# A transformer block on eight cores: row halves taken straight from PSUM, and the clamp ahead of the exponential moved to GpSimd

## The diff under test

The f32 buffer `h32` for turned rows is gone. ScalarE makes the high half in f16 directly from PSUM for each of the eight groups, and VectorE makes the low half from PSUM and the high half, in one instruction. The turned bank is given back after the low half rather than after the f32 copy. GpSimd's seven subtractions and VectorE's eight casts and one subtraction are gone. The clamp min(x, 0) of all ten units is now a GpSimd instruction right behind the add of the same unit; before, VectorE made it for units 0 to 4, and ScalarE took a Relu with a negative sign for units 5 to 9. The places of the steps in the lists of VectorE and ScalarE stay.

```diff
@@ gpsimd
             def add_rope(u):
...
                 nc.gpsimd.tensor_tensor(pairs(rot[:, u % 2]), pairs(rot[:, u % 2]), pairs(neg[:, u % 2])[:, :, ::-1], ALU.add)\
                   .then_inc(rope_added, 1)
-
-            def norm_low(k):
-
-                pool.wait_ge(n1_hi_made, k + 1)
-                nc.gpsimd.tensor_tensor(n1_lo[:, ORDER[k]], h32[:, k % 2], n1_hi[:, ORDER[k]], ALU.subtract).then_inc(n1_lo_made, 1)
+                pool.wait_ge(rope_added, u + 1)
+                nc.gpsimd.tensor_scalar(neg[:, u % 2], rot[:, u % 2], 0.0, None, ALU.min).then_inc(below_zero, 1)
@@ gpsimd's list: norm_low(1) to norm_low(7) go
@@ scalar
-            def copy_rows(k):
+            def rows_high(k):
 
                 act.wait_ge(n1_turned, k + 1)
-                if k >= 2:
-                    act.wait_ge(*rows_split(k - 2))
-                nc.scalar.activation(h32[:, k % 2], by_chunk(turn_bank["n", k]), ACT.Copy, scale=S_N).then_inc(h32_made, 1)
+                nc.scalar.activation(n1_hi[:, ORDER[k]], by_chunk(turn_bank["n", k]), ACT.Copy, scale=S_N).then_inc(n1_hi_made, 1)
 
             def exp(u):
 
-                if u < CUT_UNITS:
-                    act.wait_ge(below_zero, u + 1)
-                    nc.scalar.activation(neg[:, u % 2], neg[:, u % 2], ACT.Exp).then_inc(exp_made, 1)
-                else:
-                    act.wait_ge(rope_added, u + 1)
-                    nc.scalar.activation(neg[:, u % 2], rot[:, u % 2], ACT.Relu, scale=-1.0).then_inc(minus_below_zero, 1)
-                    act.wait_ge(minus_below_zero, u - CUT_UNITS + 1)
-                    nc.scalar.activation(neg[:, u % 2], neg[:, u % 2], ACT.Exp, scale=-1.0).then_inc(exp_made, 1)
+                act.wait_ge(below_zero, u + 1)
+                nc.scalar.activation(neg[:, u % 2], neg[:, u % 2], ACT.Exp).then_inc(exp_made, 1)
@@ vector
-            def norm_high(k):
-
-                dve.wait_ge(h32_made, k + 1)
-                nc.vector.tensor_copy(n1_hi[:, ORDER[k]], h32[:, k % 2]).then_inc(n1_hi_made, 1)
-                if k == 0:
-                    dve.wait_ge(n1_hi_made, 1)
-                    nc.vector.tensor_tensor(n1_lo[:, ORDER[0]], h32[:, 0], n1_hi[:, ORDER[0]], ALU.subtract).then_inc(n1_lo_first, 1)
+            def rows_low(k):
+
+                dve.wait_ge(n1_hi_made, k + 1)
+                nc.vector.scalar_tensor_tensor(n1_lo[:, ORDER[k]], by_chunk(turn_bank["n", k]), S_N, n1_hi[:, ORDER[k]], ALU.mult,
+                                               ALU.subtract).then_inc(n1_lo_made, 1)
...
-            def cut_above(u):
-
-                dve.wait_ge(rope_added, u + 1)
-                nc.vector.tensor_scalar(neg[:, u % 2], rot[:, u % 2], 0.0, None, ALU.min).then_inc(below_zero, 1)
@@ vector's list: norm_high(k) becomes rows_low(k) in place, cut_above(0) to cut_above(4) go
@@ tensor, turn_free; likewise in turn_queries and turn_output
-                    pe.wait_ge(*((h32_made, m + 1) if kind == "n" else (q_copied, m + 1)))
+                    pe.wait_ge(*((n1_lo_made, m + 1) if kind == "n" else (q_copied, m + 1)))
```

More of the change, by code:

```diff
@@ L40 @@
 UP_GATE_CUTS = 2 * CUTS // 3
-CUT_UNITS = 5
 BIAS_ROWS = 128
@@ L192, in block_kernel @@
         w3_cut = [(by_rows if n >= UP_GATE_CUTS else by_experts)(w3, n) for n in range(CUTS)]
-        h32 = o[:].rearrange("p i s d -> p i (s d)").rearrange("p i (c t) -> p i c t", c=DC)
         bank = [ctx.enter_context(nc.psum_tensor(f"bank{i}", [P, 512], F32)) for i in range(8)]
@@ L241, in block_kernel @@
             sem(f"ln1_{n}") for n in ("stats", "mean_var", "var_eps", "rstd", "neg_mean", "offset", "normalised")]
[L242 to L245, removed]
+        n1_turned, n1_hi_made, n1_lo_made = [sem(n) for n in ("n1_turned", "n1_hi_made", "n1_lo_made")]
+        projected, rope_multiplied, rope_added, below_zero, exp_made, elu_made = [
+            sem(n) for n in ("projected", "rope_multiplied", "rope_added", "below_zero", "exp_made", "elu_made")]
         pre_summed, pre_masked = sem("pre_summed"), sem("pre_masked")
@@ L265, in block_kernel @@
         batch_tiles = lambda n: slice(TILES * BATCHES[n][0], TILES * (BATCHES[n][-1] + 1))
-        rows_split = lambda k: (n1_lo_made, k) if k else (n1_lo_first, 1)
+        rows_split = lambda k: (n1_lo_made, k + 1)
         turns = [("n", 0), ("n", 1)]
@@ L408, in _ @@
             norm_factors(2)
-            norm_low(1)
             norm_factors(3)
-            norm_low(2)
             add_rope(0)
             add_rope(1)
-            norm_low(3)
-            norm_low(4)
             add_rope(2)
@@ L418, in _ @@
             norm_factors(4)
-            norm_low(5)
             add_rope(4)
             add_rope(5)
-            norm_low(6)
-            norm_low(7)
             add_rope(6)
@@ L597, in _ @@
             normalise(0)
-            copy_rows(0)
+            rows_high(0)
             normalise(1)
@@ L601, in _ @@
             value_weights_high()
-            copy_rows(1)
+            rows_high(1)
             bias_high(0)
@@ L605, in _ @@
             other_weights_high(0)
-            copy_rows(2)
+            rows_high(2)
             other_weights_high(1)
@@ L613, in _ @@
             exp(0)
-            copy_rows(3)
-            copy_rows(4)
+            rows_high(3)
+            rows_high(4)
             sign(0)
@@ L622, in _ @@
             values(2)
-            copy_rows(5)
+            rows_high(5)
             sum_abs(1)
@@ L630, in _ @@
             normalise(7)
-            copy_rows(6)
+            rows_high(6)
             sign(2)
@@ L635, in _ @@
             exp(4)
-            copy_rows(7)
+            rows_high(7)
             exp(5)
@@ L964, in _ @@
             modulation(0)
-            norm_high(0)
+            rows_low(0)
             tile_stats(2)
@@ L975, in _ @@
             bias_low(0)
-            norm_high(1)
+            rows_low(1)
             tile_stats(5)
             mean_var(3)
-            norm_high(2)
+            rows_low(2)
             other_weights_low(0)
@@ L984, in _ @@
             rotate(1)
-            cut_above(0)
             add_bias(1)
@@ L988, in _ @@
             elu_one(0)
-            cut_above(1)
-            norm_high(3)
-            norm_high(4)
+            rows_low(3)
+            rows_low(4)
             tile_stats(7)
@@ L997, in _ @@
             mean_var(4)
-            cut_above(2)
-            cut_above(3)
             second_modulation(0)
             elu_one(2)
-            norm_high(5)
+            rows_low(5)
             elu_one(3)
@@ L1005, in _ @@
             rotate(5)
-            norm_high(6)
+            rows_low(6)
             scales(0)
-            cut_above(4)
             gate_signs()
             elu_one(4)
-            norm_high(7)
+            rows_low(7)
             rotate(6)
@@ L1238, in turn_queries @@
                 else:
-                    pe.wait_ge(h32_made, GROUPS)
+                    pe.wait_ge(n1_lo_made, GROUPS)
                     pe.wait_ge(q_copied, 1)
```

## What the kernel has to compute

```python
h = _layernorm(x) * (1 + ca) + sa
q, k, v = heads(h @ Wq.T + bq), heads(h @ Wk.T + bk), heads(h @ Wv.T + bv)
g = sigmoid(heads(h @ Wg.T + bg))
q = elu(apply_rope(q)) + 1.0
k = elu(apply_rope(k)) + 1.0
# chunk by chunk of 64 tokens
S = S + einsum('bhtd,bhte->bhde', ki, vi); Z = Z + ki.sum(axis=2)
out = gi * einsum('bhtd,bhde->bhte', qi, S) / (einsum('bhtd,bhd->bht', qi, Z) + 1e-06)
x = x + ga * (out @ Wo.T + bo)
h = _layernorm(x) * (1 + cb) + sb
x = x + gb * (silu(h @ wu.T) * (h @ wg.T)) @ wd.T      # ternary weights
```

## Baseline

| | |
|---|---|
| time, median of 3 runs | 95.69 us (95.38 to 96.02) |
| time of the profiled execution | 95.26 us |
| its span, slowest core (all cores) | 93.5 us (92.7 to 93.5) |
| TensorE (PE) busy | 84.2 us, 90% of the span |
| VectorE (DVE) busy | 76.3 us, 82% |
| ScalarE (ACT) busy | 61.2 us, 65% |
| GpSimd (POOL) busy | 55.4 us, 59% |
| granted TensorE clock, slowest core | 1.0 |
| chain that ended last, by engine | PE 81%, DVE 8%, DMA 4% |

### One profiled run, no edit

One profiled execution on the slowest core, in us unless ns is written; L12 is line 12 of the kernel. 1 busy time (PEld: TensorE's weight loads), 2 busy tenths in 40 slices (PEclk: granted clock), 3 DMA queues, 4 the chain that ended last, 5 costly groups with the idle time before them and its releaser, 6 DMA issues.

```text
span 93.5 us, 2457 instructions; the slowest of 8 cores (92.7 to 93.5 us)
## 1 busy us (share of the span) xinstructions
PE 84.2 (90%) x938; PEld 72.9 (78%) x938; DVE 76.3 (82%) x195; ACT 61.2 (65%) x108; POOL 55.4 (59%) x64
## 2 busy tenths in 40 slices
PE   3308999899999999999999999999989999999960
PEld 3208996776888988888988897889968988888850
DVE  0195997999999999999879999999999775990560
ACT  5126284999899899999979847250764875964000
POOL 7233033599689859939898990685003148598420
PEclk9999999999999999999999999999999999999999
DMA  2979999999999300000000000000000000000033
GB/s 22 295 92 330 286 323 331 355 354 316 330 340 316 129 0 0 0 0 7 0 0 7 4 0 0 7 0 11 0 0 0 0 0 7 0 0 0 0 106 118
DMA packets 4419, 9.54 MB, mean 102 GB/s; under 512 B 436, under 2 KB 2100, under 8 KB 4024
## 3 DMA queue, kind: packets, MB, share of 16 engines
q1 hardware_dynamic: 4408, 9.40, 32.0%
HBM read 8.87 MB, written 0.52 MB: 101 GB/s over the span
## 4 chain that ended last, share of the span: by engine, by line
PE 81%; DVE 8%; DMA 4%; issue 2%; POOL 1%; ACT 1%; DVEq 0%
PE bank L1161 27%; PE bank L1330 8%; PE bank L1331 8%; PE bank L1130 7%; PE bank L1073 7%; PE bank L1174 5%; PE bank L1350 4%; PE bank L1348 4%; DMA x_sb<-in_x 4%; PE bank L1208 4%; PE bank L1105 2%; PE bank L1295 2%; DVE stats L687 2%; PE bank L1258 1%; PE bank L1229 1%
## 5 line engine op out<-in xcount | busy, mean ns | idle before, releaser
L356 POOL TENSOR_TENSOR turned<-turned 128x512 f32<-128x512 f32 x10 | 14.8, 1490 | 0.9 <-DVE turned L716 0.8
L1330 PE MATMUL bank<-n_hi,w 128*128 128x256 f16 x64 | 14.1, 272 | 0.3 <-DVE n_lo L922 0.3
L1331 PE MATMUL bank<-n_lo,w 128*128 128x256 f16 x64 | 14.1, 273 | 0.0
L362 POOL TENSOR_TENSOR n_lo<-o,n_hi 128x512 f16<-128x512 f32 x7 | 8.8, 1261 | 6.5 <-DVE n_hi L702 6.5
L1073 PE MATMUL bank<-mean_mat 128*128 128x128 f32 x66 | 11.2, 328 | 1.5 <-POOL mean_mat L332 1.5
L397 POOL TENSOR_TENSOR wa<-n 128x512 f16<-128x512 f32 x7 | 9.1, 1322 | 5.3 <-ACT n L588 5.3
L716 DVE TENSOR_TENSOR turned<-bank,rope 128x1024 f32<-128x1024 f32 x10 | 12.1, 1215 | 0.3
L1161 PE MATMUL bank<-wa_hi,n_hi 128*128 128x256 f16 x80 | 12.0, 273 | 0.0
L1161 PE MATMUL bank<-wa_hi,n_lo 128*128 128x256 f16 x80 | 12.0, 273 | 0.0
L1161 PE MATMUL bank<-wa_lo,n_hi 128*128 128x256 f16 x80 | 12.0, 273 | 0.0
L1073 PEld LDWEIGHTS bank<-mean_mat 128*128 128x128 f32 x66 | 10.3, 241 | 1.6 <-POOL mean_mat L332 1.5
(11 more groups left out here) (127 smaller groups left out, 199.3 us busy)
## 6 DMA issues: line engine op xcount, KB each, us to landing
x_sb<-in_x SPq DMA_DIRECT2D x8, 256.0 KB, 7.6
wf<-in_w_up SPq DMA_DIRECT2D x1, 1024.0 KB, 13.3
wf<-in_w_down SPq DMA_DIRECT2D x1, 1024.0 KB, 15.4
wf<-in_w_gate SPq DMA_DIRECT2D x1, 1024.0 KB, 18.6
wmod_t<-in_w_mod_a SPq DMA_DIRECT2D x2, 256.0 KB, 6.5
wa<-in_w_qg SPq DMA_DIRECT2D x1, 512.0 KB, 8.5
wmod<-in_w_mod_b SPq DMA_DIRECT2D x1, 512.0 KB, 9.2
wmod_t<-in_w_mod_t SPq DMA_DIRECT2D x1, 512.0 KB, 16.5
```

The lines of the kernel that those rows point to most:

```text
L356: nc.gpsimd.tensor_tensor(pairs(rot[:, u % 2]), pairs(rot[:, u % 2]), pairs(neg[:, u % 2])[:, :, ::-1], ALU.add)\
L362: nc.gpsimd.tensor_tensor(n1_lo[:, ORDER[k]], h32[:, k % 2], n1_hi[:, ORDER[k]], ALU.subtract).then_inc(n1_lo_made, 1)
L1330: nc.tensor.matmul(dst[:, e], w[:, c, ee], h2_hi[:, i, c], start=c == 0, stop=False)
L1331: last = nc.tensor.matmul(dst[:, e], w[:, c, ee], h2_lo[:, i, c], start=False, stop=c == DC - 1)
```

## Timing with the edit

New time over old: 1.072, so slower.

The kernel with the change took 102.48 us (median; 102.13 to 103.25), against 95.71 us before: a ratio of 1.072, with a 95% interval of 1.069 to 1.076. It is 6.8 us slower. Neither the forecast of 96.4 us nor its range, 95.5 to 97.3, held. Medians are over all executions of a kernel, and ratios leave out those in which one die was held at a lower clock or which took over 1.5% more than the fastest.

What follows compares the result with a forecast made beforehand. TensorE was taken to bound about 17 to 63 us; 0.6 us at the state sums plus 0.1 us at the exponentials made 0.7 us over the earlier kernel's 95.71, forecast 96.4 us, range 95.5 to 97.3.

Steps and rivals of the forecast that it cites:

- TensorE's row of back-to-back instructions: From about 17 to 63 us TensorE's own instructions set the time, so work taken off VectorE and ScalarE there moves nothing.
- VectorE's low half from PSUM: In the row halves, VectorE's 420 ns cast was to become a pass of about 0.7 us from PSUM.
- the state sums ahead of the numerator: Four GpSimd sums ending at 52.42 us, before TensorE's numerator at 53.13; two clamps ahead were to delay them, costing 0.6 us.
- the values ahead of the own group's state product: Values TensorE needs at 57.69 us, behind exponentials delayed by two more clamps; with the attention rows, 0.1 us.
- the clamp at 0.8 us: Estimated time of each of ten GpSimd clamps, placed between a fill of 524 ns and a subtraction of 1261 ns.
- the prediction's own sum for that place: Before the numerator: the second add ends about 1.3 us later; less 0.7 us of slack, 0.6 us is lost.
- the slack of 0.7: GpSimd's state sums ended at 52.42 us, 0.7 us ahead of TensorE's numerator at 53.13, and could absorb that much delay.
- the early clamps: GpSimd's clamps of the first units; the prediction added no delay for them, only for units 6 to 9.
- The later part: Clamps of units 6 to 9: 0.6 us at the state sums and 0.1 at the exponentials, in all 0.7 us.
- the delay of the exponentials of units 8 and 9: ScalarE's exponentials behind two more clamps; the removed Relu pass was to pay for most, leaving 0.1 us.
- the prediction's counter-case: With 0.5 us clamps and an uncontended bias, slack absorbs everything: 95.6 us or 0.2 us gained; no separate chance given.

## Afterwards

### Why the prediction was wrong

The kernel became 6.8 us slower because each of its ten clamps on GpSimd takes 1.63 us, and stands there ahead of work that TensorE then waits for. With the clamps cut to 16 of their 512 columns, the rest left unclamped and no step moved, it took 96.19 us, no different from before (ratio 1.000, 0.996 to 1.003). The prediction priced a clamp at 0.8 us, left out what the first five would cost, and put the last five too low.

**What was right.** The prediction said that TensorE's row of back-to-back instructions bounds the stretch from 17 to 63 us, so that work taken off VectorE and ScalarE wins nothing there. With the narrow clamps VectorE's five clamps and ScalarE's five Relu passes were gone, and the time did not fall. With the new row halves alone, and every clamp where it was before, the kernel took 96.41 us, 0.5% above before, although GpSimd had 8.8 us less to do. VectorE's low half from PSUM was put at about 0.7 us and took 0.683. The prediction named the clamps in GpSimd's list as the danger and forecast a loss, and it named two of the places: the state sums ahead of the numerator, and the values ahead of the own group's state product.

**The term that was mis-sized: the clamp at 0.8 us.** It took 1.48 us at its shortest and 1.63 us in the mean. The prediction bounded it by a fill of the same size, 524 ns, from below, and by a subtraction with two inputs, 1261 ns, from above, on the silent assumption that one input cannot cost more than two. It did. The Trainium skill, "GPSIMD Engine Reference", section "Engine selection", calls one-input elementwise work on GpSimd roughly line-rate and two-input work about 2x slower than VectorE's; for this form the traces disagree: at their shortest the one-input clamp took 1.48 us, the two-input add beside it 1.26, and VectorE's clamp of the same data 0.41 before. The size matters: with 389 ns a clamp nothing was lost, with 1628 ns 6.8 us were. No run has a clamp of 0.8 us, so it is not shown what that would have cost. But the price alone does not make up the miss. With the measured clamps of units 6 and 7, 1.49 and 1.80 us, the prediction's own sum for that place gives 3.3 less the 0.3 us that GpSimd idled there, less the slack of 0.7: 2.3 us where it had 0.6, an estimate.

**The step that was left out: the early clamps.** The prediction added up the delays of units 6 to 9 only. It noted that GpSimd's work hardly changes in sum, and gave the clamps of units 0 to 5 no cost. With the clamps of units 0 to 4 alone on GpSimd, the cores at full clock took 2.7 us more than before. The subtractions that left gave GpSimd idle time where it then waited for VectorE (1.72 us ahead of the third add), but the clamps came into a round: multiply on VectorE, add and clamp on GpSimd, exponential on ScalarE, and on VectorE the sum that frees the buffer for a later multiply. Each step of that round delays the next unit. Behind it, in ScalarE's list, stood the values that free TensorE's bank (TensorE stood 1.2 us at 29 us), and in GpSimd's list the factors of the last two groups (at 38 us their turning began 0.3 us late and took 1.82 us in place of 1.10).

**The later part was too cheap: 0.7 us.** With the clamps of units 5 to 9 alone on GpSimd, full-clock cores took 4.55 us more. For the delay of the exponentials of units 8 and 9 the prediction added 0.1 us, because a Relu pass of 0.63 us goes away on ScalarE. In the trace of the change ScalarE waits 4.42 us ahead of unit 8's exponential, and TensorE stands 1.54 us for the values behind it, and 0.5 us for the attention rows behind the next one. Ahead of that the numerator waited 1.05 us for the state sums. One condition of the prediction's counter-case did come true there: the residual's bias took 1.37 us in place of 2.27, and the state sums 2.76 in place of 3.65. The 1.8 us that this gave back did not suffice, since the two clamps ahead took 3.3 us.

**GpSimd's time, or what it takes from VectorE.** A long clamp can cost in two ways: work behind it on GpSimd starts later, and VectorE's instructions with two SBUF operands are held up beside it. With each clamp replaced by a power on six columns, which occupied GpSimd for 1.53 us, the kernel took 101.03 us, 5.1% above before against 7.2% for the change. VectorE's busy time fell by about half of what the clamps had added (75.5 us with narrow clamps, 77.5 with powers, 79.3 with the change). This speaks for GpSimd's time as the larger part, but no run removed the hold-up alone, and how the loss divides stays open.

### What to carry to other kernels

Price an operation on an engine by a row of that very form; if there is none, one of another form is no upper bound, and the range has to be as wide as that doubt, times the number of places. A busy share of 59% on GpSimd says nothing of room: ask for each instruction put in what stands behind it in the same list, and behind its consumer in the consumer's list, for the new stops of TensorE here came from one of those two. Taking 8.8 us of work off an engine that nothing waited for won nothing here, and putting 16 us on it cost 6.8.

### What the runs showed of the hardware

- A GpSimd TENSOR_SCALAR with min, f32, 128x512, SBUF to SBUF, took 1.48 us at its shortest, 1.63 in the mean and 1.81 at its longest; at 128x16 it took 0.24 us at its shortest. The two-input add of 128x512 took 1.26 us at its shortest.
- GpSimd's power took 1.33 us for 128x6 at its shortest and 1.53 in the mean, about as long as the clamp of 128x512.
- A VectorE instruction with two SBUF operands grew from 0.42 to 1.52 us beside GpSimd's add, and to 0.82 beside its clamp; those that read PSUM (the low halves, 683 ns; the multiplies, 1214 ns) did not change.
- A chip whose cores 2, 3, 6 and 7 were granted 0.97 of the clock, with 0.84 and 0.87 in two stretches on core 7, hid almost the whole cost of the early clamps (0.25 us on those cores, 2.75 on the others), since the slowest core sets the time.
- With every core at 0.59 of the clock the kernel with the early clamps took 147.92 us, and TensorE had no stop behind 12 us.
